# Attention maxima split on VectorE, turned by DMA and subtracted by a product on TensorE, with two projections per group

### What is the reference?

```python
# x (128, 128, 128): graphs, nodes, features; adj (128, 128, 128)
# layer 0
q, k, v = (split_heads(x @ W.T) for W in (Wq, Wk, Wv))
scores = jnp.einsum('bhqd,bhkd->bhqk', q, k) / math.sqrt(16)
scores = scores + jnp.log(adj + 1e-06)[:, None, :, :]
attn = jax.nn.softmax(scores, axis=-1)
y = jnp.einsum('bhqk,bhkd->bhqd', attn, v)   # heads joined, @ Wo.T + bo
x = _layernorm(x + y)
# layer 1: five steps of a GRU over the graph
for l in range(5):
    agg = jnp.einsum('bij,bid->bjd', adj != 0, jnp.einsum('bnd,de->bne', h, weight[l]))
    h = _gru_cell(agg, h, w_ih, w_hh, b_ih, b_hh)
x = _layernorm(x + h)
# layer 2: normalised adjacency times a dense layer; layer 3: sums over neighbours and two dense layers
```

### What does the change do?

Queries and keys are projected once per group, two products in place of four, with all 8 heads in 128 rows: block j of 32 rows holds heads 2j and 2j + 1. The keys are copied out twice, each time with the rows of the other set's heads multiplied by zero (`of_set`), so that a product over a block of 32 rows gives one head's scores. The maxima no longer change the queries. VectorE splits them into three bf16 parts by four small operations (`split_maxima`), the DMA transposes the parts (`turn_parts`), and behind the second scores TensorE adds a product of -1 with the turned parts into the same banks (`lower_rows`). The weights of queries and keys come in one load of 128 KB instead of two. All four orders and the placement of the PSUM banks are new throughout; the warm-up products read a smaller tile, and the constants of the tail are centred with other operations. The diff, cut to its core:

```diff
@@ SCHEDULE: the order on each engine, its beginning @@
     "sync": """
-        load_turned:0 load_qk_weights:0 load_qk_weights:0.1 load_attention_weights:0 load_turned:1 load_tail_weights:0
-        load_group:0 load_turned:2 load_gru_weights:0 load_adj:0 load_group:1 load_group:3 load_adj:1 load_group:2
-        load_turned:3 turn_state:0 load_adj:3 load_adj:2 turn_state:1 turn_state:2 turn_state:0.1 turn_state:1.1
...
+        load_qk_weights:0 load_turned:0 load_gru_weights:0 load_adj:0 load_attention_weights:0 load_turned:1
+        load_group:0 load_tail_weights:0 turn_parts:0 load_turned:2 turn_parts:0.1 load_group:1 load_adj:1 load_group:3
+        load_turned:3 load_group:2 turn_parts:1 turn_parts:1.1 turn_parts:2 turn_parts:2.1 turn_parts:3 turn_state:0
+        turn_parts:3.1 load_adj:2 turn_state:1 turn_state:0.1 turn_state:2 load_adj:3 turn_state:1.1 turn_state:0.2
...
     "vector": """
-        make_warm_tile:0 keys:0.0 make_ones:0 maxes:0.0 maxes:0.1 maxes:0.2 maxes:0.3 keys:0.1 lower_queries:0.0
-        maxes:0.4 maxes:0.5 make_ones:0.1 maxes:0.6 maxes:0.7 centre_tail:0 lower_queries:0.1 weigh:0.0 maxes:1.0
...
+        make_warm_tile:0 make_sets:0 make_ones:0 make_ones:0.1 keys:0 keys:0.1 connected:0 weight_range:0 maxes:0
+        maxes:0.1 maxes:0.2 maxes:0.3 maxes:0.4 split_maxima:0 maxes:0.5 maxes:0.6 maxes:0.7 split_maxima:0.1
+        centre_tail:0 maxes:1 weigh:0 maxes:1.1 maxes:1.2 weight_range:0.1 weight_range:0.2 maxes:1.3 weigh:0.1
+        split_maxima:1 tail_consts:0 weigh:0.2 weigh:0.3 maxes:1.4 maxes:1.5 maxes:1.6 maxes:1.7 weight_range:0.3
...
     "tensor": """
-        warm_up:0 project:0.0 project:0.1 project:0.2 query_rows:0.0 project:0.3 project_values:0 warm_up:0.1
-        turn_maxima:0.0 query_rows:0.1 key_rows:0.0 project:1.0 project:1.1 project:1.2 turn_maxima:0.1 query_rows:1.0
-        project:1.3 project:2.0 project:2.1 query_rows:1.1 attend:0.0 input_product:0 key_rows:0.1 turn_maxima:1.0
-        input_product:0.1 turn_heads:0.0 input_product:0.2 input_product:0.3 input_product:0.4 key_rows:1.0
...
+        warm_up:0 project:0 project:0.1 warm_up:0.1 input_product:0 query_rows:0 query_rows:0.1 project_values:0
+        project:1 project:1.1 key_rows:0 lower_rows:0 query_rows:1 input_product:0.1 input_product:0.2 input_product:0.3
+        key_rows:0.1 lower_rows:0.1 project_values:1 project:2 query_rows:1.1 project:2.1 input_product:0.4 attend:0
+        query_rows:2 attend:0.1 key_rows:1 lower_rows:1 turn_heads:0 project_values:2 turn_heads:0.1 turn_greatest:0
+        project:3 key_rows:1.1 lower_rows:1.1 turn_attended:0 spread_greatest:0 turn_attended:0.1 project:3.1
...
@@ tiles @@
-        w_qk = per(SETS, "w_qk", [P, 2 * P])
-        one_rows = sb("one_rows", [P, 1])
+        w_qk = sb("w_qk", [P, 2 * P])
+        of_set = sb("of_set", [P, SETS])
+        minus_ones = sb("minus_ones", [P, P], BF16)
...
-        qT = [per(SETS, f"qT{lane}_", [P, W]) for lane in range(PAIR)]
+        qT = per(PAIR, "qT", [P, W])
         kT = [per(SETS, f"kT{lane}_", [P, W]) for lane in range(PAIR)]
         v1 = per(PAIR, "v1", [P, G, HEADS, vw])
-        maxima = per(PAIR, "maxima", [P, SETS, G, SET, ROWS])
+        greatest = [per(SETS, f"greatest{lane}_", [P, G, SET]) for lane in range(PAIR)]
+        left_over = [per(SETS, f"left_over{lane}_", [P, G, SET]) for lane in range(PAIR)]
+        parts = [per(SETS, f"parts{lane}_", [P, G, SET, ROWS], BF16) for lane in range(PAIR)]
+        part_rows = [per(SETS, f"part_rows{lane}_", [P, G, P], BF16) for lane in range(PAIR)]
         e = per(SETS, "e", [P, SET, W])
...
@@ SyncE @@
-            def load_qk_weights(t, r):
-                sp.dma_start(w_qk[r][:], t_in["qk"][:, 2 * r * P:2 * (r + 1) * P]).then_inc(wqk_loaded[r], 16)
+            def load_qk_weights(t, _):
+                sp.dma_start(w_qk[:], t_in["qk"]).then_inc(wqk_loaded, 16)
...
+            def turn_parts(t, r):
+
+                sp.wait_ge(parts_sb.sem, parts_sb.after(t, r + 1))
+                if t >= PAIR:
+                    sp.wait_ge(st_ps.sem, st_ps.after(t - PAIR, r + 1))
+                sp.dma_start_transpose(part_rows[t % PAIR][r][:],
+                                       parts[t % PAIR][r][:].rearrange("p g j w -> p (g j w)")).then_inc(part_rows_sb[r][t].sem, 16)
...
@@ GpSimd @@
-                pool.memset(maxima[lane][:], 0.0).then_inc(blank_made, 1)
+                for r in range(SETS):
+                    pool.memset(parts[lane][r][:], 0.0).then_inc(blank_made, 1)
...
@@ ScalarE @@
-            def queries(t, r):
-                act.wait_ge(qk_ps.sem, qk_ps.after(t, 2 * r + 1))
+            def queries(t, _):
+                act.wait_ge(qk_ps.sem, qk_ps.after(t, 1))
                 if t >= PAIR:
-                    act.wait_ge(st_ps.sem, st_ps.after(t - PAIR, (r + 1) * SET // AT_ONCE))
-                act.activation(qT[t % PAIR][r][:], place("qk", t, 2 * r)[:], ACT.Copy,
+                    act.wait_ge(st_ps.sem, st_ps.after(t - PAIR, SETS))
+                act.activation(qT[t % PAIR][:], place("qk", t, 0)[:], ACT.Copy,
                                scale=float(dh) ** -0.5).then_inc(q_sb.sem, 1)
 
             def keys(t, r):
 
-                act.wait_ge(rows_made, 1 + SET)
-                act.wait_ge(qk_ps.sem, qk_ps.after(t, 2 * r + 2))
+                act.wait_ge(sets_made, 1)
+                act.wait_ge(qk_ps.sem, qk_ps.after(t, 2))
                 if t >= PAIR:
-                    act.wait_ge(st_ps.sem, st_ps.after(t - PAIR, (r + 1) * SET // AT_ONCE))
-                act.activation(kT[t % PAIR][r][:], place("qk", t, 2 * r + 1)[:], ACT.Identity,
-                               bias=one_rows[:]).then_inc(k_sb[t], 1)
+                    act.wait_ge(st_ps.sem, st_ps.after(t - PAIR, r + 1))
+                act.activation(kT[t % PAIR][r][:], place("qk", t, 1)[:], ACT.Copy,
+                               scale=of_set[:, r:r + 1]).then_inc(k_sb[t], 1)
 
...
@@ VectorE @@
+            def make_sets(t, _):
+
+                dve.wait_ge(ident_made, 1)
+                dve.tensor_reduce(of_set[:], ident[:].rearrange("p (j r d) -> p r j d", r=SETS, d=dh), AX_XY,
+                                  ALU.add).then_inc(sets_made, 1)
+                dve.memset(minus_ones[:], -1.0).then_inc(minus_made, 1)
+
...
             def keys(t, r):
 
-                dve.wait_ge(rows_made, 1 + SET)
-                dve.wait_ge(qk_ps.sem, qk_ps.after(t, 2 * r + 2))
-                dve.tensor_scalar(kT[t % PAIR][r][:], place("qk", t, 2 * r + 1)[:], one_rows[:], None,
-                                  ALU.add).then_inc(k_sb[t], 1)
+                dve.wait_ge(sets_made, 1)
+                dve.wait_ge(qk_ps.sem, qk_ps.after(t, 2))
+                dve.tensor_scalar(kT[t % PAIR][r][:], place("qk", t, 1)[:], of_set[:, r:r + 1], None,
+                                  ALU.mult).then_inc(k_sb[t], 1)
 
             def maxes(t, h):
                 r, j = divmod(h, SET)
-                dve.wait_ge(blank_made, PAIR)
                 dve.wait_ge(s_ps.sem, s_ps.after(t, h // AT_ONCE + 1))
+                dve.tensor_reduce(greatest[t % PAIR][r][:, :, j], by_graph(place("s", t, h)[:]), AX_X,
+                                  ALU.max).then_inc(max_sb.sem, 1)
+
+            def split_maxima(t, r):
+
+                top, rest, part = (a[t % PAIR][r] for a in (greatest, left_over, parts))
+                dve.wait_ge(blank_made, PAIR * SETS)
+                dve.wait_ge(max_sb.sem, max_sb.after(t, (r + 1) * SET))
                 if t >= PAIR:
-                    dve.wait_ge(m_ps.sem, m_ps.after(t - PAIR, r + 1))
-                dve.tensor_reduce(maxima[t % PAIR][:, r, :, j, 0], by_graph(place("s", t, h)[:]), AX_X,
-                                  ALU.max).then_inc(max_sb.sem, 1)
-
-            def lower_queries(t, r):
-
-                dve.wait_ge(m_ps.sem, m_ps.after(t, r + 1))
-                dve.tensor_tensor(qT[t % PAIR][r][:], qT[t % PAIR][r][:], place("m", t, r)[:],
-                                  ALU.subtract).then_inc(lower_sb.sem, 1)
+                    dve.wait_ge(part_rows_sb[r][t].sem, part_rows_sb[r][t].after(t - PAIR))
+                link(dve.scalar_tensor_tensor(part[:, :, :, 0], top[:], 1.0, top[:], ALU.mult, ALU.max))
+                dve.scalar_tensor_tensor(rest[:], top[:], 1.0, part[:, :, :, 0], ALU.mult, ALU.subtract)
+                link(dve.scalar_tensor_tensor(part[:, :, :, 1], top[:], 1.0, part[:, :, :, 0], ALU.mult, ALU.subtract))
+                dve.scalar_tensor_tensor(part[:, :, :, 2], rest[:], 1.0, part[:, :, :, 1], ALU.mult,
+                                         ALU.subtract).then_inc(parts_sb.sem, 1)
 
...
-                dve.tensor_tensor(o_n[:, :, r * SET:(r + 1) * SET], heads_rows(t, r)[:, :, :, 0:dh],
+                dve.tensor_tensor(o_n[:, :, r::SETS], heads_rows(t, r)[:, :, :, 0:dh],
...
@@ TensorE @@
-                    ins = pe.matmul(dst[:], warm_tile[:, 0:P], warm_tile[:], start=True, stop=True)
```

(138 more changed lines are left out.)

241 lines of the change are left out of this document (107 added, 134 removed).

### What did one profiled run look like?

The page is one execution under the profiler, slowest core; times in us unless marked ns, Lnnn a source line. Parts: engine busy times, 40 slices in busy tenths (PEclk is TensorE's granted clock), DMA queues, the critical chain, the costliest instruction groups (busy, mean ns, idle before and its releaser), DMA issues.

```text
span 204.3 us, 4945 instructions; the slowest of 8 cores (202.2 to 204.3 us)
## 1 busy us (share of the span) xinstructions
PE 190.2 (93%) x1716; PEld 117.7 (58%) x1716; DVE 163.2 (80%) x376; ACT 154.2 (75%) x330; POOL 99.5 (49%) x126
## 2 busy tenths in 40 slices
PE   7999999999999999999999999999998799798861
PEld 2565567777777655565554454544554476676640
DVE  0279999989899898898979998999999965765231
ACT  2127487798968999789898979898869599955631
POOL 6000747572972679744324265136223742787631
PEclk9999999999999999999999999999999999999997
DMA  3739900100140233311562251425110600003110
GB/s 115 216 114 238 300 15 3 51 5 3 25 134 5 51 29 76 55 33 20 103 55 55 50 106 24 79 51 105 23 29 0 56 0 2 0 0 94 41 50 26
DMA packets 27975, 12.44 MB, mean 61 GB/s; under 512 B 21552, under 2 KB 26032, under 8 KB 27952
## 3 DMA queue, kind: packets, MB, share of 16 engines
q1 hardware_dynamic: 27952, 12.14, 27.2%
HBM read 5.85 MB, written 1.05 MB: 34 GB/s over the span
## 4 chain that ended last, share of the span: by engine, by line
PE 71%; DVE 7%; ACT 7%; issue 6%; DMA 4%; POOL 3%; POOLq 0%; DVEq 0%; ACTq 0%; SPq 0%
PE bank L1300 27%; PE bank L1236 9%; PE bank L1220 7%; PE bank L1176 6%; PE bank L1181 5%; DMA hn<-h 4%; PE bank L1269 4%; PE bank L1342 4%; PE bank L1388 3%; PE bank L1200 3%; ACT squares L772 2%; POOL h L671 2%; ACT w_in L691 2%; PE bank L1194 2%; PE bank L1380 2%
## 5 line engine op out<-in xcount | busy, mean ns | idle before, releaser
L1300 PE MATMUL bank<-agg,w_in 128*128 128x512 f16 x180 | 45.2, 379 | 0.0
L671 POOL TENSOR_TENSOR h<-hT,h 128x512 f16<-128x512 f32 x20 | 23.1, 1159 | 44.6 <-ACT h L796 44.4
L1300 PE MATMUL bank<-h,w_hh 128*128 128x512 f16 x180 | 44.8, 379 | 0.0
L666 POOL TENSOR_TENSOR e<-e,adj_eps 128x512 f32<-128x512 f32 x16 | 20.5, 1297 | 26.5 <-ACT adj_eps L709 16.4
L1300 PEld LDWEIGHTS bank<-h,w_hh 128*128 128x128 f16 x180 | 16.8, 98 | 17.8 <-DVE hT L1097 0.5
L1300 PEld LDWEIGHTS bank<-agg,w_in 128*128 128x128 f16 x180 | 16.5, 98 | 17.8 <-issue 2.7
L967 DVE TENSOR_REDUCE maxima<-bank 128x4 f32<-128x512 f32 x32 | 20.6, 680 | 1.9 <-PE bank L1236 1.9
L1077 DVE SCALAR_TENSOR_TENSOR bank<-bank,unscale,hn 128x512 f32<-128x512 f32 x20 | 15.1, 756 | 3.0 <-PE bank L1300 2.6
L1220 PE MATMUL bank<-xT,w_qk 128*128 128x512 f32 x32 | 16.8, 644 | 0.1
L827 ACT ACTIVATE hn<-bank,w_gru 128x512 f32<-128x512 f32 x20 | 13.6, 685 | 3.9 <-DVE bank L1077 3.7
L808 ACT ACTIVATE bank<-bank,b_half,half_unscale 128x512 f32<-128x512 f32 x20 | 14.9, 747 | 1.9 <-PE bank L1300 1.9
(11 more groups left out here) (130 smaller groups left out, 402.6 us busy)
## 6 DMA issues: line engine op xcount, KB each, us to landing
xT<-in_x_T SPq DMA_DIRECT2D x4, 256.0 KB, 3.1
x<-in_x SPq DMA_DIRECT2D x4, 256.0 KB, 7.4
adjT<-in_adj_T SPq DMA_DIRECT2D x4, 256.0 KB, 8.5
adj<-in_adj SPq DMA_DIRECT2D x4, 256.0 KB, 6.3
out<-x SPq DMA_DIRECT2D x3, 256.0 KB, 2.6
w_tail<-in_tail SPq DMA_DIRECT2D x1, 457.5 KB, 6.1
w_gru<-in_gru SPq DMA_DIRECT2D x1, 387.0 KB, 7.0
w_l<-in_L_weight_T SPq DMA_DIRECT2D x1, 320.0 KB, 5.2
```

What stands on the lines that cost most here:

```text
L666: pool.tensor_tensor(ev, ev, adj_eps[t % PAIR][:], ALU.mult).then_inc(prob_sb[1].sem, 1)
L671: pool.tensor_tensor(h16[t % LANES][:, 1, cols], hT[t][:, cols], h16[t % LANES][:, 0, cols], ALU.subtract).then_inc(hlo_sb[t], 1)
L1300: ins = pe.matmul(dst[:, 0:CW], w(a)[:, cols], state(b), start=(start and n == 0), stop=(stop and n == 2))
```

### What were the times without the change?

| | us |
|---|---|
| time, median of 3 runs (range) | 205.81 (205.71 to 206.46) |
| the profiled execution: its own time | 206.18 |
| its span on the slowest core | 204.3 |
| TensorE busy | 190.2 (93%) |
| VectorE busy | 163.2 (80%) |
| ScalarE busy | 154.2 (75%) |
| GpSimd busy | 99.5 (49%) |
| share of TensorE in the chain that ended last | 71% |

### What happened to the run time?

The edit hardly moved the run time (+0.5%).

| | before | after |
|---|---|---|
| time, median of 8 runs (range), us | 206.15 (205.71 to 206.51) | 207.34 (206.41 to 209.61) |
| ratio after / before | | 1.005, 95% interval 1.0029 to 1.0071 |
| span of the profiled execution, us | 204.3 | 205.2 |
| TensorE busy, us | 190.2 | 184.7 |
| VectorE busy, us | 163.2 | 168.6 |

A forecast was written before the change was run, and what follows sets the result against it. TensorE bounds the attention before, VectorE from 15 to 60 us after. TensorE's -9.2 us, +3 held back by VectorE and +1.5 for the maxima's longer way were given as about -4.5: 201.3 us, 8 times in 10 between 197.0 and 205.5.

The forecast's parts named there:

- TensorE sets the pace of the attention before, with VectorE close behind: From 20 to 60 us before the change: TensorE busy 10.00 us of 10 per window, VectorE 9.22 to 9.85.
- VectorE would be the limit afterwards: From 15 to 60 us VectorE, not TensorE, becomes the limit and holds back about a third of the gain.
- TensorE's balance: Attention stage: projections save 6.9 us, turns of the maxima at most 4.7, lowering products cost 2.4; balance -9.2 us.
- the price of the splits on VectorE: VectorE in the attention: 32 tiny chained operations at 0.15 to 0.17 us plus links, some 6 us.
- it stays where it is: VectorE's load in the attention: 5.4 us of subtractions leave, some 6 us of tiny operations come.
- What TensorE's saving is worth: TensorE's -9.2 us, about a third held back by VectorE (+3); what is saved early reaches the end behind the GRU stage.
- The longer way through the DMA: Maxima to exponentials: split and DMA transpose take 3.1 us; only at the start 1 to 2 us show.
- The way to a slower kernel named in the prediction: Transposes wait behind big loads, exponentials come late, VectorE's chained operations lengthen its 95%-full stretch: 208 us; slower had chance 0.13.
- The forecast's own sum: Whole kernel: -9.2 for TensorE, +3 held back by VectorE, +1.5 for the maxima's longer way, stated as about -4.5 us.

### Why was the prediction wrong: the splits wait for GpSimd?

The prediction gave 201.3 us, 4.5 us of gain; the kernel took 207.34 us, 1.2 us above the 206.15 us of before by medians (ratio 1.005). The main cause is that small VectorE operations waited for running GpSimd instructions, which the forecast had at nothing: with those waits taken out of the splits of the maxima, the kernel took 203.11 us (ratio 0.983), a gain near the forecast one and inside its range of 197.0 to 205.5 us. Step by step:

- **That TensorE sets the pace of the attention before, with VectorE close behind, was read rightly.** From 20 to 70 us it was busy 50.00 us, VectorE 47.01. That VectorE would be the limit afterwards was right too: 48.52 us of these 50, TensorE 42.77.
- **TensorE's balance, 9.2 us less, was right in its terms.** The projections went from 16.8 to 9.9 us of busy time, 6.9 us less as forecast; the turns of the maxima left, 5.0 us of busy time; and the product that subtracts the maxima added 0.21 us to the chain of waits where 0.3 was forecast, since its four row blocks overlap. TensorE's busy time as a whole fell by 5.5 us only, and where the rest of it went was not traced. The Trainium skill, "TensorEngine Tiling (Array Packing)", section "Theoretical Speedup", gives up to four times for a contraction over 32 rows or fewer; the trace agrees, by 0.21 us for four products of 512 columns together, where a single f16 product of 512 columns over all 128 rows has 0.25 us of busy time (45.1 us for 180).
- **The step that failed is the price of the splits on VectorE.** The 32 tiny operations that split the maxima into three bf16 parts were put at 6 us, from rows of 0.15 to 0.17 us, against 5.4 us of subtractions that left, "it stays where it is"; a wait for GpSimd was no term of the sum. They took 10.5 us. Four of the 32 took 1.04 to 1.25 us: they began while a GpSimd instruction of 1.2 to 1.3 us was running, and ended 0.1 us behind it. This is the main cause: with as many operations of the same size in the same order, but each a reduction that reads one SBUF tensor in place of two, none was long and the kernel took 203.11 us, 4.2 us less. (Other waits of VectorE shifted with them, so that all its waits for GpSimd up to 75 us fell by 3.5 us, from 6.5 to 3.0.) The rows used for the price could not show it, as GpSimd held up no VectorE operation in that stage of the kernel before.
- **Why they wait.** The splits with two SBUF inputs waited, and the reductions with one that stood in their place did not. That run changed the kind of operation together with the number of inputs, so these runs do not separate the two; and one input alone is not enough. With the splits left out and one rounded maximum used, a `tensor_scalar` with a constant on 16 elements, one SBUF input, took 1.21 us beside a GpSimd instruction in place of 0.17. The Trainium skill, "SBUF — State Buffer", section "Who interferes with whom", states that a VectorE instruction with two SBUF inputs contends with a GpSimd instruction that reads SBUF, that the later one blocks for the whole instruction, and that `tensor_reduce` does not contend on trn2. The traces agree: 1.14 us for a split that meets GpSimd, up to the end of that instruction, 0.23 us for its median, 0.17 to 0.22 us for the reductions in the midst of one. All 32 splits have two SBUF inputs, the first too, which reads the same tensor twice.
- **What TensorE's saving is worth stays open.** The forecast took 9.2 us off and gave a third back to VectorE, 6.2 us left. With the projections of groups 1 to 3 issued twice, 5.2 us of TensorE work moved the end by 2.7 us; but VectorE's waits for GpSimd were 2.1 us shorter in that run than in the kernel after, so between half and nine tenths of the work counts. That is an estimate of 4.8 to 8.5 us for 9.2, and the forecast's 6.2 lies in it. In the kernel before the rate was not measured.
- **The longer way through the DMA was sized about right.** 1.5 us were set aside for it. With the transpose of the parts cut loose from the maxima the kernel took 206.3 us, 1 us less (1.4 us by the ratios). The transpose of the parts took 2.5 us from issue to landing.
- **The way to a slower kernel named in the prediction was half right.** It had VectorE's chained operations lengthen its full stretch, which happened, but mostly by their waits and not by their number: with the splits left out altogether and one rounded maximum used, the kernel took 202.82 us, no clear difference from 203.11 us with all 32 operations at their plain price (the mean core was 1 us shorter). The other half, transposes stuck behind the big loads and exponentials late for every group, did not show: the transposes took 4.2 us at most.

The forecast's own sum, -9.2 + 3 + 1.5, gives -4.7 us, not quite the "about -4.5" that it states. The measured terms do not close to 1.2 us in one way only: TensorE's saving is known as 4.8 to 8.5 us, the waits of the splits cost 4.2 us, the way by the DMA 1.0 us, and up to 1 us of the splits' own work showed. What is left lies in part in other waits. The order and the banks are new throughout (the change of order alone was not tried), and in the new order other VectorE operations with two SBUF inputs wait for GpSimd as well, 2.8 us up to 75 us, which did not in the old one. No run took these alone out, so what they cost at the end is not shown. First the kernel before, then after, for the small product of mean and deviation in the norm (ns min/median/max):

```profile
L1028 DVE SCALAR_TENSOR_TENSOR shift<-mean_var,rstd x11: 98/153/161, 44.5 to 168.5; 128x2 f32<-128x2 f32 x8, 128x4 f32<-128x4 f32 x3
```

```profile
L1042 DVE SCALAR_TENSOR_TENSOR shift<-mean_var,rstd x11: 91/153/1236, 48.7 to 171.2; 128x2 f32<-128x2 f32 x8, 128x4 f32<-128x4 f32 x3
```

### What carries over to other kernels?

Before a small VectorE operation is priced by its size, look at what kind it is, how many SBUF inputs it has and what GpSimd runs at that time: with two inputs its price can be the rest of the GpSimd instruction on top, here up to 1.25 us for 16 elements, and as VectorE was full, the kernel was 4.2 us faster once 3.7 us of such waits were gone. An order that keeps such operations apart from GpSimd holds only as long as the real times follow the planned ones. The form that ran through beside GpSimd here is a reduction over an axis of one element; a `tensor_scalar` with one input did not. Or the operation can be left out where the mathematics allows it (a softmax needs no exact maximum). And where two engines are both over nine tenths full, work taken from one can be worth less than itself: add some of it again and measure, and count the other waits of that run too, as the added work shifts what meets what.

### What did the runs show of the hardware?

- A reduction of VectorE over 16 elements with one SBUF input took 0.17 to 0.22 us while a GpSimd `tensor_tensor` ran; a `scalar_tensor_tensor` of the same size with two SBUF inputs, even the same tensor twice, took up to 1.25 us, and a `tensor_scalar` of the same size with one SBUF input and a constant 1.21 us (0.17 us where no GpSimd instruction ran beside it).
- Four bf16 products of 512 columns, each on its own 32 rows and into its own bank, added 0.21 us together to the chain of waits.
- Eight more fp32 projections, each issued again right behind itself, came with a granted clock of 0.81 of full speed, between the levels of 1.2 and 2.4 GHz, on four of the eight cores (six in one execution), from about 10 us until late in the kernel, and 225 to 227 us in place of 204 to 210 us on the others; with six more, of groups 1 to 3 alone, all cores stayed at a mean of 0.983 or above. In the profiled execution the four were two cores of each die. The windows of one of the four, TensorE busy without a break before the clock fell:

```profile
5.00:10.00 5.00, 5.00 (x12) 2.06 (x11) 0.86 (x2) 0.60 (x1) 0.00 (x0) 0.99 0.94 285
10.00:15.00 5.00, 4.66 (x75) 3.94 (x75) 4.80 (x11) 1.09 (x2) 2.19 (x3) 0.81 0.53 178
```
